# Self-attention: folding key tiles on GpSimd before the sums, and a new order on every engine

**Profile.** The page is one execution under the profiler, slowest core; times in us unless marked ns, Lnnn a source line. Parts: engine busy times, 40 slices in busy tenths (PEclk is TensorE's granted clock), DMA queues, the critical chain, the costliest instruction groups (busy, mean ns, idle before and its releaser), DMA issues. The chain is left out here.

```text
span 3471.4 us, 92148 instructions
## 1 busy us (share of the span) xinstructions
PE 3225.2 (93%) x36044; PEld 2220.8 (64%) x36044; DVE 2480.0 (71%) x4971; ACT 1967.6 (57%) x3555; POOL 1252.5 (36%) x1587
## 2 busy tenths in 40 slices
PE   4999999999999679999999479999999999999996
PEld 3666666666666357777777346666666666666664
DVE  3888888888888557778877356666666666666652
ACT  3777777777777356666666124444444444444443
POOL 3444444444444155555555112222222222222211
PEclk9999999999999789999999779999999999999996
DMA  1111111111110021111111110000000000000000
GB/s 45 32 31 32 33 33 33 33 33 33 33 33 30 29 60 58 58 58 58 58 58 54 58 46 17 29 29 29 29 29 29 29 29 29 29 29 29 17 15 25
DMA packets 81499, 125.44 MB, mean 36 GB/s; under 512 B 16471, under 2 KB 31404, under 8 KB 80684
## 3 DMA queue, kind: packets, MB, share of 16 engines
q1 hardware_dynamic: 81068, 119.55, 10.8%
HBM read 69.19 MB, written 50.33 MB: 34 GB/s over the span
## 5 line engine op out<-in xcount | busy, mean ns | idle before, releaser
L557 ACT ACTIVATE a_e<-a_scores_ps,a_score_mul 128x1024 f32<-128x1024 f32 x512 | 570.4, 1114 | 270.0 <-PE a_scores_ps L401 265.5
L661 DVE TENSOR_TENSOR a_p<-a_e,a_spread_ps 128x1024 uint8<-128x1024 f32 x512 | 605.9, 1215 | 138.9 <-PE a_spread_ps L424 138.8
L1788 DVE SCALAR_TENSOR_TENSOR ff_u<-ff_a_ps,ff_bias_a,ff_gate 128x512 f32<-128x512 f32 x256 | 191.2, 747 | 364.3 <-PE ff_a_ps L242 269.2
L1729 ACT ACTIVATE ff_gate<-ff_g_ps,ff_bias_g 128x512 f32<-128x512 f32 x256 | 175.7, 687 | 473.2 <-PE ff_g_ps L242 470.9
L1081 ACT ACTIVATE a_e<-a_scores_ps,a_score_mul 128x512 f32<-128x512 f32 x320 | 215.3, 693 | 133.9 <-PE a_scores_ps L991 132.8
L1195 DVE TENSOR_TENSOR a_p<-a_e,a_spread_ps 128x512 uint8<-128x512 f32 x320 | 213.6, 686 | 93.8 <-PE a_spread_ps L1013 93.7
L242 PE MATMUL ff_out_ps<-ff_w_hi,ff_u_hi 128*128 128x256 f16 x1024 | 280.3, 274 | 0.0
L242 PE MATMUL ff_out_ps<-ff_w_lo,ff_u_hi 128*128 128x256 f16 x1024 | 280.0, 273 | 0.0
L242 PE MATMUL ff_out_ps<-ff_w_hi,ff_u_lo 128*128 128x256 f16 x1024 | 279.8, 273 | 0.0
L412 PE MATMUL a_sums_ps<-a_e,a_sum_sel 128*32 128x128 f32 x8192 | 278.4, 277 | 0.6 <-ACT a_e L557 0.6
L412 PEld LDWEIGHTS a_sums_ps<-a_e,a_sum_sel 128*32 128x32 f32 x8192 | 209.1, 110 | 34.7 <-issue 14.1
(11 more groups left out here) (319 smaller groups left out, 8421.1 us busy)
## 6 DMA issues: line engine op xcount, KB each, us to landing
a_xs<-x_dram SPq DMA_DIRECT2D x64, 256.0 KB, 2.7
x<-a_y SPq DMA_DIRECT2D x64, 256.0 KB, 2.0
a_x_ring<-x SPq DMA_DIRECT2D x64, 256.0 KB, 2.7
x<-a_x_ring SPq DMA_DIRECT2D x64, 256.0 KB, 2.7
ff_x<-x SPq DMA_DIRECT2D x32, 512.0 KB, 3.6
out_dram<-ff_z_wide SPq DMA_DIRECT2D x32, 512.0 KB, 2.8
a_ctx<-ctx_dram SPq DMA_DIRECT2D x64, 77.0 KB
ff_ctx<-ctx_dram SPq DMA_DIRECT2D x32, 154.0 KB
```

Source lines behind the costliest of these rows:

```text
L557: nc.scalar.activation(e[:, j % 2, u], scores_ps, ACT.Exp, scale=score_mul[:, 0:1]).then_inc(s["exp_out"], 1)
L661: nc.vector.tensor_tensor(p_bytes[u], e[:, j % 2, u], spread_ps[u % 2][:].unsqueeze(2).to_broadcast([P, HU, TT, N]), ALU.mult).then_inc(s[ ...
L1729: nc.scalar.activation(gate[:, f % 2], g_ps[f % 2][:], ACT.Gelu, bias=bias_g[:, f:f + 1], scale=1.0 / (SZ * SW)).then_inc(s["gate_out"], 1)
L1788: nc.vector.scalar_tensor_tensor(out=u[:, f % 2], in0=a_ps[f % 2][:], scalar=bias_a[:, f:f + 1], in1=gate[:, f % 2], op0=ALU.add, op1=ALU. ...
```

**Starting point.**

| | before |
|---|---|
| time, median of 3 | 3475.35 us (3472.64 to 3475.49) |
| the profiled execution | 3473.24 us, span 3471.4 us |
| TensorE matmul busy over the span | 3225.2 us, 93% |
| VectorE | 2480.0 us, 71% |
| ScalarE | 1967.6 us, 57% |
| GpSimd | 1252.5 us, 36% |

**Computes.**

```python
def _fq(x, delta, zp, n_bits):
    xi = _round_ste(x / delta) + zp
    xq = jnp.clip(xi, 0.0, 2.0 ** n_bits - 1.0)
    return (xq - zp) * delta

def _attn(x, ctx, wq, wk, wv, wo, bo, dq, dk, dv, dw):
    q = (x @ wq).reshape(b, n, H, DH).transpose(0, 2, 1, 3)
    k = (ctx @ wk).reshape(b, m, H, DH).transpose(0, 2, 1, 3)
    v = (ctx @ wv).reshape(b, m, H, DH).transpose(0, 2, 1, 3)
    sim = jnp.einsum('bhid,bhjd->bhij', _fq(q, dq, 128.0, 8), _fq(k, dk, 128.0, 8)) * SCALE
    attn = jax.nn.softmax(sim, axis=-1)
    out = jnp.einsum('bhij,bhjd->bhid', _fq(attn, dw, 0.0, 8), _fq(v, dv, 128.0, 8))
    out = out.transpose(0, 2, 1, 3).reshape(b, n, D)
    return out @ wo + bo
h1 = _ln(x, ln1_g, ln1_b)
x = _attn(h1, h1, a1_wq, a1_wk, a1_wv, a1_wo, a1_bo, d_q1, d_k1, d_v1, d_w1) + x
```

**Patch.** Before the sums of units 0 to 5 (pairs 0 to 2), GpSimd adds the two key tiles of a unit's exponentials into a new buffer `folded`, and the sums of these pairs take one matmul where two were; pair 3 sums as before. The widening of k to float16 moves from GpSimd to ScalarE. On all engines the order of the pieces in a step is new: the transposed z is cast one step earlier, quantise 6 and 7, the residual and the store come one step later, the projections of v and of the output are cut in halves (`project_v` and `project_o` take the half `tt`), some buffer waits follow the new order, and each pipeline is one step longer at both ends (`ahead=4, behind=3`).

```diff
--- before.py
+++ after.py
 
     UNITS, HU = H // 2, 2
     PAIRS = UNITS // 2
+    FOLDED = 6
 
...
         e = sc.sb("e", [P, 2, UNITS, HU, TT, N])
+        folded = sc.sb("folded", [P, FOLDED, HU, N])
         recip = sc.sb("recip", [P, QH])
...
         def run(eng, emit):
-            run_steps(eng, emit, ahead=3, behind=2, unroll=B)
+            run_steps(eng, emit, ahead=4, behind=3, unroll=B)
...
                 def sums(t, j, pair):
                     if pair == 0:
                         hold(pe, s["recip_out"], t)
-                    pe.wait_ge(s["exp_out"], UNITS * t + 2 * pair + 2)
-                    for tt in range(TT):
+                    if 2 * pair < FOLDED:
+                        pe.wait_ge(s["fold_out"], FOLDED * t + 2 * pair + 2)
+                    else:
+                        pe.wait_ge(s["exp_out"], UNITS * t + 2 * pair + 2)
+                    for tt in range(1 if 2 * pair < FOLDED else TT):
                         for half in range(2):
                             for c in range(4):
-                                ins = nc.tensor.matmul(sums_ps[32 * c:32 * c + 32, 0:QH], sum_sel[:, pair, half, :],
-                                                       e[:, j % 2, 2 * pair + c // 2, c % 2, tt, half * QH:(half + 1) * QH],
+                                cols = slice(half * QH, (half + 1) * QH)
+                                moving = folded[:, 2 * pair + c // 2, c % 2, cols] if 2 * pair < FOLDED else e[:, j % 2, 2 * pair + c // 2, c % 2, tt, cols]
+                                ins = nc.tensor.matmul(sums_ps[32 * c:32 * c + 32, 0:QH], sum_sel[:, pair, half, :], moving,
                                                        start=pair == 0 and tt == 0 and half == 0,
                                                        stop=pair == PAIRS - 1 and tt == TT - 1 and half == 1)
                     ins.then_inc(s["sums_done"], 1)
...
+                def project_v(t, j, tt):
+                    if tt == 0:
+                        pe.wait_ge(s["q8_out"], KT * (t + 1))
+                    cols = slice(tt * P, (tt + 1) * P)
+                    ins = split_matmul(nc, v_ps[:, tt, :], [(zt_hi[:, k, cols], zt_lo[:, k, cols]) for k in range(KT)],
+                                       [(wv_hi[:, k, :], wv_lo[:, k, :]) for k in range(KT)])
+                    if tt == TT - 1:
+                        ins.then_inc(s["v_done"], 1)
+
+                def project_o(t, j, tt):
+                    if tt == 0:
+                        pe.wait_ge(s["o_hi_out"], t + 1)
+                        pe.wait_ge(s["o_lo_out"], t + 1)
+                        hold(pe, s["zt_lo_out"], min(t + 5, B))
+                        hold(pe, s["k8_out"], KT * min(t + 4, B))
+                        hold(pe, s["y_out"], t)
+                    cols = slice(tt * P, (tt + 1) * P)
+                    ins = split_matmul(nc, wo_ps[:, tt, :], [(o_hi[:, k, cols], o_lo[:, k, cols]) for k in range(KT)],
+                                       [(wo_hi[:, k, :], wo_lo[:, k, :]) for k in range(KT)])
+                    if tt == TT - 1:
+                        ins.then_inc(s["wo_done"], 1)
 
...
                         scores(t, j, 1)
                     if prep:
                         project_q(t + 1, j + 1)
+                    if cur:
+                        scores(t, j, 2)
+                    if prep:
+                        project_k(t + 1, j + 1)
+                    if cur:
+                        scores(t, j, 3)
                     if done:
                         weigh(t - 2, j - 2, 3)
-                    if cur:
-                        scores(t, j, 2)
-                    if prep:
-                        project_k(t + 1, j + 1)
                     if quant:
                         spread(t - 1, j - 1, 0)
                         spread(t - 1, j - 1, 1)
-                    if cur:
-                        sums(t, j, 0)
-                        scores(t, j, 3)
+                    if prep:
+                        project_v(t + 1, j + 1, 0)
+                    if cur:
+                        scores(t, j, 4)
                     if quant:
                         spread(t - 1, j - 1, 2)
                     if prep:
-                        project_v(t + 1, j + 1)
-                    if cur:
-                        scores(t, j, 4)
-                    if quant:
-                        spread(t - 1, j - 1, 3)
-                    if cur:
-                        sums(t, j, 1)
+                        project_v(t + 1, j + 1, 1)
+                    if cur:
+                        sums(t, j, 0)
                         scores(t, j, 5)
-                    if quant:
-                        spread(t - 1, j - 1, 4)
-                    if done:
-                        project_o(t - 2, j - 2)
-                    if cur:
-                        scores(t, j, 6)
-                    if quant:
-                        spread(t - 1, j - 1, 5)
-                    if cur:
-                        sums(t, j, 2)
-                    if quant:
-                        weigh(t - 1, j - 1, 0)
-                        spread(t - 1, j - 1, 6)
-                    if cur:
-                        scores(t, j, 7)
-                    if quant:
-                        spread(t - 1, j - 1, 7)
                     if turned:
                         turn_z(t + 2, j + 2)
                     if quant:
+                        spread(t - 1, j - 1, 3)
+                        weigh(t - 1, j - 1, 0)
+                    if cur:
+                        scores(t, j, 6)
+                    if quant:
+                        spread(t - 1, j - 1, 4)
+                    if cur:
+                        sums(t, j, 1)
+                    if quant:
+                        spread(t - 1, j - 1, 5)
+                    if done:
+                        project_o(t - 2, j - 2, 0)
+                    if cur:
+                        scores(t, j, 7)
+                    if done:
+                        project_o(t - 2, j - 2, 1)
+                    if quant:
+                        spread(t - 1, j - 1, 6)
+                    if cur:
+                        sums(t, j, 2)
+                    if quant:
                         weigh(t - 1, j - 1, 1)
+                        spread(t - 1, j - 1, 7)
                 run(pe, emit)
...
+                def widen_k(t, j, h):
+                    if h == 0:
+                        act.wait_ge(s["k8_out"], KT * (t + 1))
+                        hold(act, s["scores_done"], UNITS * (t - 1))
+                    nc.scalar.activation(k16[:, j % 2, h], k8[:], ACT.Copy, scale=parity[:, h:h + 1]).then_inc(s["k16_out"], 1)
+
...
                 def emit(t, j):
-                    prep, cur, done = real(t + 1), real(t), real(t - 2)
-                    if prep:
-                        high_z(t + 1, j + 1)
+                    turned, prep, cur, done = real(t + 2), real(t + 1), real(t), real(t - 2)
                     if cur:
                         exp(t, j, 0)
+                        widen_v(t, j, 0)
                         exp(t, j, 1)
+                        widen_v(t, j, 1)
+                        exp(t, j, 2)
+                    if prep:
+                        round_q(t + 1, j + 1)
+                    if cur:
+                        exp(t, j, 3)
+                    if prep:
+                        round_k(t + 1, j + 1)
+                    if cur:
+                        exp(t, j, 4)
                     if done:
                         high_o(t - 2, j - 2)
-                    if cur:
-                        exp(t, j, 2)
-                    if prep:
-                        round_q(t + 1, j + 1)
-                    if cur:
-                        exp(t, j, 3)
-                    if prep:
-                        round_k(t + 1, j + 1)
-                    if cur:
-                        exp(t, j, 4)
                     if prep:
                         widen_q(t + 1, j + 1)
                     if cur:
                         exp(t, j, 5)
+                    if turned:
+                        high_z(t + 2, j + 2)
+                    if cur:
                         exp(t, j, 6)
                     if prep:
-                        widen_v(t + 1, j + 1, 0)
+                        widen_k(t + 1, j + 1, 0)
                     if cur:
                         exp(t, j, 7)
                     if prep:
-                        widen_v(t + 1, j + 1, 1)
+                        widen_k(t + 1, j + 1, 1)
                 run(act, emit)
 
...
                 def emit(t, j):
                     turned, prep, quant, done = real(t + 2), real(t + 1), real(t - 1), real(t - 2)
-                    if prep:
-                        low_z(t + 1, j + 1)
+                    if real(t - 3):
+                        residual(t - 3, j - 3)
                     if quant:
                         reciprocals(t - 1, j - 1)
+                    if done:
```

(102 more changed lines are left out.)

**Predicted.** TensorE was taken to bound self-attention, with three engines wanting 15 to 15.8 us an element and 16.1 us allowed, 1.3 us less: 3475 - 64 x 1.3 + 4 = 3396 us, range 3364 to 3445.

**After the run.** Run time went down by 2.6%.

The changed kernel takes 3382.52 us (median of 4, 3379.81 to 3384.93) against 3475.18 us: 92.7 us less, a ratio of 0.9739 with a 95% interval of 0.9728 to 0.9751. Its profiled span is 3380.6 us.

A forecast was written before the change was run, and what follows sets the result against it.

The forecast's parts named there:

- TensorE is the limit in self-attention: In self-attention, about 1,120 of 3,475 us, TensorE was taken as the limit: busy 940.9 of 956 us.
- The fold removes 1.62 us of TensorE an element: Self-attention sums on TensorE: three of four pairs run half their matmuls, taking 3/8 of 4.31 us, 1.62 us an element.
- The order fills VectorE's wait: Two quantisations and the normalisation between reciprocal and first quantisation should fill VectorE's 2.1 us an element wait for the spread.
- VectorE has the same work, 15.2 us an element: VectorE in self-attention: its work was claimed to stay unchanged at 15.2 us an element.
- ScalarE 14.0 us and GpSimd 12.2 us an element: ScalarE gains two widenings of k, reaching 14.0 us; GpSimd loses two widenings and gains six adds, reaching 12.2 us.
- The rest of the sum: Self-attention at 16.1 us an element, 1.3 us less; 64 elements, plus 4 us drain, give 3396 us.
- The 4 us for a longer drain: One more pipeline stage to drain was forecast to add 4 us to the kernel's time.
- The strongest way to end slower: GpSimd's float32 adds stretch VectorE's eight quantisations from 1.2 to 1.5 us each, about 3490 us; any slower outcome 0.10.

**Why the prediction was right.**

The main cause of the measured 92.7 us is that TensorE loses 1.3 us of float32 sum matmuls per batch element (4.31 to 3.01 us, times 64), in an order that lets VectorE follow: VectorE's wait of 2.1 us an element behind the chain sum, reciprocal, split, spread is filled with the last two quantisations of the element before. Neither does it alone. With the fold alone in the old order the kernel took 3471.1 us, 5.5 us less than before; with the new order and the widening of k on ScalarE but no fold 3448.1 us, 28.5 us less; with all of it 3382.5 us. So the fold was worth 65.6 us in the new order and 5.5 in the old. And with nothing but those two quantisations put back at the end of their step, the changed kernel took 3445.9 us: VectorE waited 2.7 us an element again.

Point by point:

- TensorE is the limit in self-attention: right for the changed kernel, half right for the one before. TensorE was 98.4% busy before and is 98.6% busy after. Taking 0.4 us more of sums an element from the changed kernel gave 15.6 us more, taking 0.46 us from VectorE gave nothing. But before the change VectorE's 15.2 us of work and 2.1 us of wait filled the 17.4 us of an element as well, and in the old order 1.3 us less of TensorE's work gave next to nothing.
- The fold removes 1.62 us of TensorE an element (3/8 of 4.31): mis-sized. It was 1.30 us by busy time. A pair's 32 matmuls took 1.08 us and a folded pair's 16 take 0.64 to 0.65, not 0.54. An estimate from these two: 27 ns for each matmul and 0.2 us for each group, however short. TensorE needed 15.8 us an element, not 15.5.
- The order fills VectorE's wait: right, and it carries more than the prediction gave it. The sum took the whole gain from TensorE's work and mentioned the wait as a side condition; the runs show that without it nearly nothing of TensorE's saving comes out.
- VectorE has the same work, 15.2 us an element: too low by 0.3 us. Most of it is the normalisation, which runs twice an element and grew from 847 to 965 ns on average. Before, one of the two took 1.30 us beside GpSimd's add of the output bias and the other 0.40; now they take 0.61 us beside the last step of the split and 1.36 beside the first add of the fold. It cost no time here, as VectorE isn't the limit.
- ScalarE 14.0 us and GpSimd 12.2 us an element: 13.7 and 12.2 measured. A widening of k took 712 ns for the 620 assumed, and an add of the fold 1288 ns for 1270.
- The rest of the sum: 16.1 us an element was forecast and 16.0 measured, and that they are so close is partly luck. The forecast was 15.5 us of TensorE's work and 0.6 us allowed because three nearly full engines and one score buffer won't fit perfectly; measured were 15.8 us of work and 0.2 of idle time. The 0.4 us an element that the new order gives without the fold had no term. With the order in place the fold gave 65.6/64 = 1.0 us of its 1.3. The one score buffer may keep back some of the rest: TensorE's weight loads for the scores wait 57.2/54.1 = 1.1 us an element for the exponentials, against 0.9 without the fold; that it is the cause isn't shown. The 4 us for a longer drain didn't come: from the last score matmul to the last residual both kernels take 23.8 us. The stage starts 3.5 us earlier instead. 3396 us was forecast, 13.5 us too high.
- The strongest way to end slower, quantisations held up by GpSimd's adds: it didn't happen. They took 1211 ns with the folds and 1210 without. What GpSimd holds up is the normalisation.

**What to carry to other kernels.**

When the busiest engine gets less work, look for the second engine whose busy time plus one fixed wait already fills the period (here 15.2 + 2.1 of 17.4 us): without filling that wait nearly the whole saving was lost, and 5.5 us came out where the new order gave 65.6. Such a wait can be filled by work of another element, but the places of the other pieces have to fit: with the wait filled in an otherwise old order, the waits changed places and the kernel took 3593.2 us, 120 us more than before. To learn which of two nearly full engines is the limit, take a little work from each in turn.

**What the runs showed of the hardware.**

VectorE's normalisation (128x256 float32, SBUF to SBUF) took 0.40 us with nothing of GpSimd beside it. Beside an add of GpSimd that had started 0.1 us before it, it ended only 0.15 us behind the end of that add. In the kernel before, beside GpSimd's add of the output bias (start us, us; they end at 610.53 and 610.38):

```profile
609.23 1.30 DVE L649 TENSOR_SCALAR a_z<-a_xs,a_mean_var,a_rstd 128x256 f32<-128x256 f32 x1
```

```profile
609.11 1.27 POOL L763 TENSOR_TENSOR a_xb<-a_xs,a_bo_wide 128x512 f32<-128x512 f32 x1
```

In the changed kernel, beside the first add of the fold (they end at 602.37 and 602.22):

```profile
601.01 1.36 DVE L669 TENSOR_SCALAR a_z<-a_xs,a_mean_var,a_rstd 128x256 f32<-128x256 f32 x1
```

```profile
600.90 1.32 POOL L757 TENSOR_TENSOR a_folded<-a_e 128x512 f32<-128x512 f32 x1
```

Its times in the changed kernel spread from 407 ns to 1357:

```profile
L669 DVE TENSOR_SCALAR a_z<-a_xs,a_mean_var,a_rstd x108: 407/618/1357, 184.3 to 1033.0; 128x256 f32<-128x256 f32 x108
```

The figures after the count are least, median and most ns. It goes the other way too. In the changed kernel with two quantisations put back, the normalisation started first and the split's first operation on GpSimd beside it; the normalisation took 361 ns on average, and GpSimd's operation 774 ns, where it takes 612 in the changed kernel:

```profile
L743 POOL TENSOR_SCALAR a_piece_a<-a_recip,a_piece 128x128 bf16<-128x128 f32 x50 | 38.7, 774 | 46.4 <-DVE a_recip L676 46.4
...
L669 DVE TENSOR_SCALAR a_z<-a_xs,a_mean_var,a_rstd 128x256 f32<-128x256 f32 x100 | 31.9, 361 | 0.0
```

Quantise, with one operand in SBUF and one in PSUM, was not held up: its longest was 1225 ns before and after.

By the Trainium skill, "SBUF — State Buffer", section "SBUF: two separate sides", the two engines share a pair of ports under an exclusive lock, which the first to start keeps for the whole instruction; a VectorE operation takes it if it runs in a two-port mode, or if it has two SBUF inputs and the GpSimd operation reads SBUF. The trace agrees with the waiting: the normalisation ends 0.15 us behind the add that started first, and quantise, which has one input in SBUF, keeps its 1.21 us. That the normalisation ran in a two-port mode is not shown by a run.

GpSimd's add of two 128x512 float32 tiles took 1.27 to 1.29 us on average wherever it stood, and six of them an element beside VectorE at 97% busy were not slowed visibly.
